# Second experts as three single passes, with their weights' low halves streamed per block

## The chip, the cores and the metric

The program runs on one core of one Trainium2 chip. The metric is the device time of one execution in microseconds; the profiled span is slightly shorter. TensorE, VectorE (DVE), ScalarE (ACT), GpSimd (POOL) and SyncE (SP) each run their own instruction stream; semaphores order them.

## The reference

Two layers of cross attention and mixture of experts over x of 8 x 256 tokens, 256 channels. The last part is what the change is about:

```python
x = x + L0_xattn(layernorm(x), ...)   # 64 sets, top 2
x = x + L0_ffn(layernorm(x), ...)     # 16 experts of 96, top 4, and a shared one
x = x + L1_xattn(layernorm(x), ...)   # 16 heads over 64 context rows
x = x + L1_ffn(layernorm(x), ...)

def L1_ffn(x, w_gate, w1, w2, w3):    # 8 experts, inner width 704, top 2
    router_logits = xf @ w_gate.T
    routing_weights = softmax_integer(router_logits)
    top_w, top_i = jax.lax.top_k(routing_weights, 2)
    top_w = top_w / top_w.sum(axis=-1, keepdims=True)
    combine = jnp.zeros((T, E), xf.dtype).at[jnp.arange(T)[:, None], top_i].add(top_w)
    for e in range(E):
        h = jax.nn.silu(xf @ w1[e].T) * (xf @ w3[e].T)
        out = out + combine[:, e:e + 1] * (h @ w2[e].T)
```

## The kernel before

All tokens (16 tiles of 128 rows) stay in x_sb. Stage by stage: first attention (to about 140 us), first experts (to 384 us), second attention (to 513 us), routing of the second experts (to 550 us), and their blocks (to the end).

**First experts** (up0, down0 from L801). For 4 groups of 512 tokens and 13 chunks of the inner width, TensorE makes up for a chunk and then down for the one before it. Each product is three single passes in the float32r type, by in_parts (L795): high x high, low x high, high x low. ScalarE's silu_group (L583) takes silu of a chunk, VectorE multiplies, and makes the high half of the hidden rows by a cast (L1269) and the low half by subtractions (L1273). The halves of these weights are made once, by a ScalarE copy (L551) and a GpSimd subtraction (L433). Meanwhile SP waits; once this layer is done (b_down) it loads the second experts' weights, 7 of 8 experts at once (L357), the last after the attention no longer uses its place (L360). They lie in wexp, 8 x 4352 columns of fp32 for each of 128 partitions.

**Second experts.** Routing sorts the token rows into 39 blocks of 128, each of one expert; blk_i holds the expert's column offset in wexp, and slot_row the rows. For each block i:
- GpSimd gathers the rows by an indirect DMA into xg (L505); TensorE turns them (turn_slots, L1006), ScalarE copies them to xt1 (copy_slot_rows, L666, semaphore d_xt).
- up1 (L1009): 8 fp32 matmuls of 352 columns on weights at a dynamic column of wexp (d_up).
- ScalarE takes silu (L673), VectorE multiplies into h1 (L1470, d_hidden), TensorE turns h1 (turn_hidden, L1021, d_turned), ScalarE copies it to hT (L679, L681, d_hT).
- down1 (L1030): 6 fp32 matmuls of 256 columns (d_down); VectorE weighs the result (weighted, L1463, d_y); GpSimd adds it to out_rows by an indirect DMA (L513).

The profile shows an fp32 matmul as two records. TensorE's order is written out:

```python
def block_pe(i, k, more=True):
    up1(i, k, expert_of(i))
    if k:
        down1(i - 1, k - 1, expert_of(i - 1))
    if more:
        turn_slots(i + 1, k + 1)
    turn_hidden(i, k)
```

expert_of loads the expert's offset from SBUF into a register (L1043). d_down counts one for each finished down1. SP has nothing to do in this stage: its last wait is for d_added, the count of added blocks.

## Time and profile before

| | |
|---|---|
| median of 3 runs | 907.2 us (904.75 to 908.92) |
| profiled execution | 907.46 us |
| its span | 905.6 us |
| mean granted TensorE clock | 0.913 |
| TensorE busy (matmul) | 804.4 us, 89% |
| TensorE weight loads | 612.7 us, 68% |
| VectorE, ScalarE, GpSimd busy | 399.2, 222.7, 201.6 us |
| DMA moved | 43.19 MB |

The engine rows give busy time over the whole span. Which of them sets the time is another question in each stage; the rows that answer it stand below.

### The profile page before, as it was taken

The numbers are of one execution on the slowest core, as the hardware profiler recorded it, in microseconds if no ns is written. First come the engines' busy times: TensorE is split into PE (matmuls) and PEld (weight loads), VectorE is DVE, ScalarE is ACT, GpSimd is POOL, SyncE is SP. The second block draws the span as 40 slices with busy tenths as digits, with TensorE's granted clock in tenths as the row PEclk, the third lists the DMA queues.
The fourth block names the chain that finished last, engine by engine and source line by source line (L and its number), as shares of the span: only waits on it lengthen the run. The fifth ranks groups of instructions, "written<-read, shape, count | busy, mean of one in ns | idle before, by whom it ended". The sixth has DMA issues, their size and how long they took to land.

```text
span 905.6 us, 12942 instructions
## 1 busy us (share of the span) xinstructions
PE 804.4 (89%) x4238; PEld 612.7 (68%) x4239; DVE 399.2 (44%) x1069; ACT 222.7 (25%) x399; POOL 201.6 (22%) x199
## 2 busy tenths in 40 slices
PE   4948977999999999988898626999999999999995
PEld 4726766888888888776666524666666666666663
DVE  5963775557666566606888571111111111111111
ACT  1422122111111111245555401222222222222221
POOL 3540170000000000161110052233232332323322
PEclk9955557999999999997999757999999999999999
DMA  9600000000000000194000710121121211212111
GB/s 210 251 0 0 1 1 0 1 1 1 1 1 0 0 0 0 63 431 202 2 1 2 245 39 23 24 35 24 34 35 24 35 24 34 35 23 35 24 28 18
DMA packets 23825, 43.19 MB, mean 48 GB/s; under 512 B 7825, under 2 KB 21138, under 8 KB 22386
## 3 DMA queue, kind: packets, MB, share of 16 engines
q1 hardware_dynamic: 16306, 32.55, 10.1%
q0 software_dynamic: 7488, 10.23, 6.9%
q8 instruction: 19, 0.31, 0.1%
q14 instruction: 12, 0.10, 0.0%
HBM read 33.20 MB, written 9.57 MB: 47 GB/s over the span
## 4 chain that ended last, share of the span: by engine, by line
PE 78%; DVE 14%; issue 3%; DMA 2%; POOL 1%; ACT 1%; DVEq 0%; SPq 0%; POOLq 0%; ACTq 0%
PE ps L1017 21%; PE ps L1036 12%; PE ps L797 8%; PE ps L798 8%; PE ps L799 8%; PE ps L1027 3%; DVE arena L1304 2%; PE ps L1006 2%; PE ps L951 2%; DVE t L1141 1%; PE ps L905 1%; PE ps L868 1%; PE ps L738 1%; PE ps L698 1%; PE ps L768 1%
## 5 line engine op out<-in xcount | busy, mean ns | idle before, releaser
L1017 PE MATMUL ps<-wexp,arena 128*128 x624 | 197.2, 469 | 0.6 <-ACT arena L666 0.6
L1017 PEld LDWEIGHTS ps<-wexp,arena 128*128 128x128 f32 x624 | 116.6, 192 | 66.1 <-issue 9.1
L1470 DVE TENSOR_TENSOR arena<-arena,ps 128x704 f32<-128x704 f32 x39 | 34.6, 887 | 244.3 <-ACT arena L673 244.3
L1036 PE MATMUL ps<-wexp,arena 128*128 x468 | 115.1, 387 | 1.0 <-ACT arena L681 1.0
L513 POOL DMA_INDIRECT out_rows<-arena,slot_row x39 | 61.8, 1585 | 231.3 <-DVE arena L1463 231.3
L1036 PEld LDWEIGHTS ps<-wexp,arena 128*128 128x128 f32 x468 | 85.5, 189 | 30.3 <-issue 14.2
L415 POOL TENSOR_TENSOR rstd<-ve,mhalf 128x2 f32 (+1 forms) x32 | 22.9, 714 | 361.1 <-DVE ve L1075 361.1
L797 PE MATMUL ps<-xn_high,gu_high 128*128 (+3 forms) x208 | 92.6, 445 | 0.2
L798 PE MATMUL ps<-xn_low,gu_high 128*128 (+3 forms) x208 | 82.4, 396 | 0.0
L799 PE MATMUL ps<-xn_high,gu_low 128*128 (+3 forms) x208 | 82.3, 395 | 0.0
L591 ACT ACTIVATE wexp<-ps 128x512 f32<-128x512 f32 (+1 forms) x52 | 31.0, 597 | 188.3 <-PE ps L799 188.3
L673 ACT ACTIVATE arena<-ps 128x704 f32<-128x704 f32 x39 | 29.5, 757 | 161.1 <-PE ps L1017 161.1
L797 PE MATMUL ps<-dn_high,h_high 128*128 128x256 f32 (+1 forms) x208 | 59.0, 284 | 3.6 <-DVE h_low L1273 3.6
L1259 DVE TENSOR_TENSOR wexp<-wexp,ps 128x512 f32<-128x512 f32 (+1 forms) x52 | 35.7, 686 | 55.8 <-ACT wexp L591 55.5
L798 PE MATMUL ps<-dn_low,h_high 128*128 128x256 f32 (+1 forms) x208 | 58.8, 283 | 0.0
L799 PE MATMUL ps<-dn_high,h_low 128*128 128x256 f32 (+1 forms) x208 | 58.7, 282 | 0.0
L799 PEld LDWEIGHTS ps<-xn_high,gu_low 128*128 128x128 f32 (+1 forms) x208 | 39.3, 189 | 9.4
L797 PEld LDWEIGHTS ps<-xn_high,gu_high 128*128 128x128 f32 (+1 forms) x208 | 40.2, 193 | 7.9 <-issue 0.8
L798 PEld LDWEIGHTS ps<-xn_low,gu_high 128*128 128x128 f32 (+1 forms) x208 | 39.7, 191 | 8.3
L797 PEld LDWEIGHTS ps<-dn_high,h_high 128*128 128x128 f32 (+1 forms) x208 | 39.6, 191 | 7.0 <-DVE h_low L1273 5.0
L666 ACT ACTIVATE arena<-ps 128x256 f32<-128x256 f32 x39 | 14.9, 383 | 117.4 <-PE ps L1006 117.4
L505 POOL DMA_INDIRECT arena<-xn_rows,slot_row x39 | 38.6, 990 | 22.5 <-issue 11.0
(247 smaller groups left out, 1205.7 us busy)
## 6 DMA issues: line engine op xcount, KB each, us to landing
wexp<-in_wexp SPq DMA_DIRECT2D x8, 2176.0 KB, 21.7
wexp<-in_gu SPq DMA_DIRECT2D x2, 1632.0 KB, 8.8
out_rows<-x_sb SPq DMA_DIRECT2D x1, 2048.0 KB, 15.7
xn_rows<-xmem SPq DMA_DIRECT2D x4, 512.0 KB, 4.6
wexp<-in_dn SPq DMA_DIRECT2D x1, 1664.0 KB, 16.1
x_sb<-in_x SPq DMA_DIRECT2D x1, 1536.0 KB, 8.3
wexp<-in_ctxT SPq DMA_DIRECT2D x4, 256.0 KB
arena<-xn_rows,slot_row POOLq DMA_INDIRECT x39, 2.8
```

Of the source, the lines that this page charges most:

```text
L505: pool.indirect_dma_start(out=xg[:, i % 2, :], out_offset=None, in_=xn_rows, in_offset=bass.IndirectOffsetOnAxis(ap=slot_row[:, i:i + 1], ...
L513: pool.indirect_dma_start(out=out_rows, out_offset=bass.IndirectOffsetOnAxis(ap=slot_row[:, i:i + 1], axis=0), in_=yb[:, i % 2, :], in_off ...
L591: act.activation(sg0[0:rows, c % 2, :], bank(c % 2)[0:rows, :], ACT.Silu).then_inc(b_silu, 1)
L673: act.activation(sg1.rearrange("p (a n) -> p a n", a=2), bank(0, 2).rearrange("p (a n) -> p a n", a=2)[:, :, 0:HALF1], ACT.Silu).then_inc( ...
L797: pe.matmul(out, high, rows_high, start=start, stop=False, skip_group_check=True)
L798: pe.matmul(out, high, rows_low, start=False, stop=False, skip_group_check=True)
L799: return pe.matmul(out, low, rows_high, start=False, stop=stop, skip_group_check=True)
L1017: mm = pe.matmul(bank(2 * part + half)[:, 0:HALF1], xt1[:, k % 2, h, :], wexp[:, bass.ds(expert + col, HALF1)], start=(h == 0), stop=(h == ...
L1027: mm = pe.transpose(bank(4, 2)[0:n, c * P:(c + 1) * P], h1[:, c * P:c * P + n], ident[:, :])
L1036: mm = pe.matmul(bank(6)[:, 0:D], hT[0:n, c, :], wexp[0:n, bass.ds(expert + (KD * W13 + c * D), D)], start=(c == 0), stop=(c == C1 - 1))
L1259: dve.tensor_tensor(hm0[0:rows_, c % 2, :], sg0[0:rows_, c % 2, :], bank(2 + c % 2)[0:rows_, :], ALU.mult).then_inc(b_prod, 1)
L1470: dve.tensor_tensor(h1.rearrange("p (a n) -> p a n", a=2), sg1.rearrange("p (a n) -> p a n", a=2), bank(2, 2).rearrange("p (a n) -> p a n" ...
```

## The change

**Passes.** up1 and down1 of the second experts use in_parts: three float32r passes for each product, with high and low halves of both operands. x_high, x_low and hT_high, hT_low take the places of xt1 and hT: ScalarE copies the high half out of PSUM, VectorE's new low_rows and low_hidden subtract it from what PSUM holds. d_xt is now given by VectorE, and d_xhigh by ScalarE.

**Making the halves.** While the first experts run, the second experts' weights go through SBUF in 68 parts of 512 columns: SP loads a part into one of four places, ScalarE copies it to part_hi (high_part, one or two after each silu), GpSimd subtracts into part_lo (low_part), and SP stores both in device memory, as w_hi_rows and w_lo_rows. For this ScalarE's and GpSimd's loops over groups are written out.

**Using them.** The high halves are loaded where the weights were loaded before, w_hi lying over wexp. The low halves are loaded block by block on SP (load_low): the up part (2816 columns, two places up_low) and four chunks of the down part (1024 columns, two places), and the last two chunks (512 columns, a single place). They lie where x_sb and xmem lay, free by then. x_sb, kT, arena and the rest of the memory plan are moved accordingly, xg and yb into kT's place.

```diff
@@ -42,6 +42,9 @@
 COLS = NBLK + NBLK % 2
 BATCH = 4
 HALF = H // 4 * NK
+PART = 512
+NPART = E1 * WE // PART
+U1 = KD * W13
 
 
 def exp_coefficients(degree=8):
...
@@ -351,13 +373,33 @@
             sp.dma_start(xn_v[:, NT, :], filler).then_inc(fill_done, 16)
             sp.dma_start(rows_v[:, NT, :], filler).then_inc(rest_done, 16)
 
+            w_flat = wexp_in.rearrange("p e c -> p (e c)")
+
+            def load_part(n):
+                if n >= 4:
+                    sp.wait_ge(p_lo, n - 3)
+                sp.dma_start(part_w[:, n % 4, :], w_flat[:, n * PART:(n + 1) * PART]).then_inc(p_in[n % 4], 16)
+            sp.wait_ge(x_new, XA)
+            for n in range(3):
+                load_part(n)
+            for n in range(NPART):
+                if n + 3 < NPART:
+                    load_part(n + 3)
+                sp.wait_ge(p_hi, n + 1)
+                sp.dma_start(w_hi_rows[:, n * PART:(n + 1) * PART], part_hi[:, n % 2, :].bitcast(F32)).then_inc(hi_out[n % 2], 16)
+                sp.wait_ge(p_lo, n + 1)
+                sp.dma_start(w_lo_rows[:, n * PART:(n + 1) * PART], part_lo[:, n % 2, :].bitcast(F32)).then_inc(lo_out[n % 2], 16)
+
             sp.wait_ge(b_down, 4 * C0)
+            for n in range(2):
+                sp.wait_ge(hi_out[n], 16 * (NPART // 2))
+                sp.wait_ge(lo_out[n], 16 * (NPART // 2))
             sp.dma_start(bo_rows, bo1_in.partition_broadcast(P)).then_inc(in_bo, 16)
             for e in range(7):
-                sp.dma_start(wexp[:, e * WE:(e + 1) * WE], wexp_in[:, e, :]).then_inc(in_exp0, 16)
+                sp.dma_start(w_hi[:, e * WE:(e + 1) * WE].bitcast(F32), w_hi_rows[:, e * WE:(e + 1) * WE]).then_inc(in_exp0, 16)
 
             sp.wait_ge(x_new, XC)
-            sp.dma_start(wexp[:, last:last + WE], wexp_in[:, 7, :]).then_inc(in_exp7, 16)
+            sp.dma_start(w_hi[:, last:last + WE].bitcast(F32), w_hi_rows[:, last:last + WE]).then_inc(in_exp7, 16)
 
             sp.dma_start(rows_v[:, 0:NT, :], x_sb[:, :, :]).then_inc(res_done, 16)
 
@@ -368,6 +410,24 @@
             sp.wait_ge(fill_done, 16)
             sp.wait_ge(res_done, 16)
             sp.wait_ge(xn_stored, 16 * NT // 4)
+
+            def load_low(i, k):
+                expert = sp.value_load(blk_i[0:1, i:i + 1], min_val=0, max_val=(E1 - 1) * WE)
+                if k >= 2:
+                    sp.wait_ge(d_up, i - 1)
+                sp.dma_start(up_low[:, k % 2, :].bitcast(F32), w_lo_rows[:, bass.ds(expert, U1)]).then_inc(in_up[k % 2], 16)
+                if k >= 2:
+                    sp.wait_ge(d_down, i - 1)
+                sp.dma_start(down_low[:, 4 * (k % 2):4 * (k % 2) + 4, :].bitcast(F32), w_lo_rows[:, bass.ds(expert + U1, 4 * D)].rearrange(
+                    "p (c d) -> p c d", d=D)).then_inc(in_down[k % 2], 16)
+                if k >= 1:
+                    sp.wait_ge(d_down, i)
+                sp.dma_start(down_low[:, 8:10, :].bitcast(F32), w_lo_rows[:, bass.ds(expert + (U1 + 4 * D), 2 * D)].rearrange(
+                    "p (c d) -> p c d", d=D)).then_inc(in_tail, 16)
+            sp.wait_ge(blk_ready, 1)
+            sp.wait_ge(d_logits, 1)
+            for i in range(NBLK):
+                load_low(i, i)
             sp.wait_ge(d_added, 16 * NBLK)
 
 
@@ -448,7 +508,20 @@
             pool.tensor_tensor(dn_low, dn0, dn_high.bitcast(F32), ALU.subtract).then_inc(w_low, 1)
             for b in range(2, B):
                 low_rows(b)
-            power(2)
+
+            def low_part(n):
+                pool.wait_ge(p_hi, n + 1)
+                if n >= 2:
+                    pool.wait_ge(lo_out[n % 2], 16 * (n // 2))
+                pool.tensor_tensor(part_lo[:, n % 2, :], part_w[:, n % 4, :], part_hi[:, n % 2, :].bitcast(F32),
+                                   ALU.subtract).then_inc(p_lo, 1)
+            for g in range(NG):
+                for n in range(NPART // NG):
+                    low_part(g * (NPART // NG) + n)
+                    if g and n in (2, 5):
+                        power_of(2, 2 * g - 2 + n // 5)
+            power_of(2, B - 2)
+            power_of(2, B - 1)
 
             def diagonal(b, k):
                 if k >= 2:
@@ -591,7 +664,17 @@
                     act.activation(sg0[0:rows, c % 2, :], bank(c % 2)[0:rows, :], ACT.Silu).then_inc(b_silu, 1)
                     if k and c in (9, 11):
                         copy_batch(2, g * 2 - 2 + (c - 9) // 2, 0)
-            each(act, NG, 1, 1, silu_group)
+                    for n in range(g * 17 + c + (c + 2) // 3, g * 17 + min(c + 1 + (c + 3) // 3, 17)):
+                        high_part(n)
+
+            def high_part(n):
+                act.wait_ge(p_in[n % 4], 16 * (n // 4 + 1))
+                if n >= 2:
+                    act.wait_ge(hi_out[n % 2], 16 * (n // 2))
+                    act.wait_ge(p_lo, n - 1)
+                act.activation(part_hi[:, n % 2, :], part_w[:, n % 4, :], ACT.Copy).then_inc(p_hi, 1)
+            for g in range(NG):
+                silu_group(g, g)
 
             act.wait_ge(in_rest, 16 * 5)
 
@@ -663,8 +746,8 @@
 
             def copy_slot_rows(i, k):
                 act.wait_ge(d_xturned, i + 1)
-                act.activation(xt1[:, k % 2, :, :], bank(7)[:, 0:D].rearrange("p (k n) -> p k n", k=KD),
-                               ACT.Copy).then_inc(d_xt, 1)
+                act.activation(x_high[:, k % 2, :, :], bank(7)[:, 0:D].rearrange("p (k n) -> p k n", k=KD),
+                               ACT.Copy).then_inc(d_xhigh, 1)
 
             def block_act(i, k, more=True):
                 act.wait_ge(d_up, i + 1)
@@ -676,9 +759,12 @@
                 if more:
                     copy_slot_rows(i + 1, k + 1)
                 act.wait_ge(d_turned, i + 1)
-                act.activation(hT[:, 0:C1 - 1, :], bank(4, 2)[:, 0:(C1 - 1) * P].rearrange("p (c n) -> p c n", n=P),
+                if k:
+                    act.wait_ge(d_down, i)
+                act.activation(hT_high[:, 0:4, :], bank(4).rearrange("p (c n) -> p c n", n=P),
                                ACT.Copy).then_inc(d_hT, 1)
-                act.activation(hT[0:64, C1 - 1, :], bank(4, 2)[0:64, (C1 - 1) * P:C1 * P], ACT.Copy).then_inc(d_hT, 1)
+                act.activation(hT_high[:, 4, :], bank(5)[:, 0:P], ACT.Copy)
+                act.activation(hT_high[0:64, 5, :], bank(5)[0:64, P:2 * P], ACT.Copy).then_inc(d_hT, 1)
             copy_slot_rows(0, 0)
             each(act, NBLK - 1, 2, 2, block_act)
             block_act(NBLK - 1, 2, False)
@@ -1010,31 +1096,37 @@
                 pe.wait_ge(d_xt, i + 1)
                 if k:
                     pe.wait_ge(d_hidden, i)
+                pe.wait_ge(in_up[k % 2], ((i // 2) * 16 if isinstance(i, int) else (i - k % 2) * 8) + 16)
                 for part in range(2):
                     for half in range(2):
                         for h in range(KD):
                             col = h * W13 + part * I1 + half * HALF1
-                            mm = pe.matmul(bank(2 * part + half)[:, 0:HALF1], xt1[:, k % 2, h, :],
-                                           wexp[:, bass.ds(expert + col, HALF1)], start=(h == 0), stop=(h == KD - 1))
+                            mm = in_parts(bank(2 * part + half)[:, 0:HALF1], x_high[:, k % 2, h, :], x_low[:, k % 2, h, :],
+                                          w_hi[:, bass.ds(expert + col, HALF1)], up_low[:, k % 2, col:col + HALF1],
+                                          h == 0, h == KD - 1)
                 mm.then_inc(d_up, 1)
 
             def turn_hidden(i, k):
                 pe.wait_ge(d_hidden, i + 1)
                 if k:
-                    pe.wait_ge(d_hT, i * 2)
+                    pe.wait_ge(d_hTlow, i * 2)
                 for c in range(C1):
                     n = min(P, I1 - c * P)
                     mm = pe.transpose(bank(4, 2)[0:n, c * P:(c + 1) * P], h1[:, c * P:c * P + n], ident[:, :])
                 mm.then_inc(d_turned, 1)
 
             def down1(i, k, expert):
-                pe.wait_ge(d_hT, i * 2 + 2)
+                pe.wait_ge(d_hTlow, i * 2 + 2)
                 if k:
                     pe.wait_ge(d_y, i)
+                pe.wait_ge(in_down[k % 2], ((i // 2) * 16 if isinstance(i, int) else (i - k % 2) * 8) + 16)
                 for c in range(C1):
                     n = min(P, I1 - c * P)
-                    mm = pe.matmul(bank(6)[:, 0:D], hT[0:n, c, :], wexp[0:n, bass.ds(expert + (KD * W13 + c * D), D)],
-                                   start=(c == 0), stop=(c == C1 - 1))
+                    if c == 4:
+                        pe.wait_ge(in_tail, i * 16 + 16)
+                    mm = in_parts(bank(6)[:, 0:D], hT_high[0:n, c, :], hT_low[0:n, c, :],
+                                  w_hi[0:n, bass.ds(expert + (U1 + c * D), D)],
+                                  down_low[0:n, 4 * (k % 2) + c if c < 4 else 4 + c, :], c == 0, c == C1 - 1)
                 mm.then_inc(d_down, 1)
 
             def expert_of(i):
@@ -1463,7 +1555,21 @@
                 dve.tensor_scalar(yb[:, k % 2, :], bank(6)[:, 0:D], slot_w[:, bass.ds(i, 1)], None,
                                   ALU.mult).then_inc(d_y, 1)
 
-            def block_dve(i, k):
+            def low_rows(i, k):
+                dve.wait_ge(d_xhigh, i + 1)
+                dve.tensor_tensor(x_low[:, k % 2, :, :], bank(7)[:, 0:D].rearrange("p (k n) -> p k n", k=KD),
+                                  x_high[:, k % 2, :, :].bitcast(F32), ALU.subtract).then_inc(d_xt, 1)
+
+            def low_hidden(i, k):
+                dve.wait_ge(d_hT, i * 2 + 1)
+                dve.tensor_tensor(hT_low[:, 0:4, :], bank(4).rearrange("p (c n) -> p c n", n=P),
+                                  hT_high[:, 0:4, :].bitcast(F32), ALU.subtract).then_inc(d_hTlow, 1)
+                dve.wait_ge(d_hT, i * 2 + 2)
+                dve.tensor_tensor(hT_low[:, 4, :], bank(5)[:, 0:P], hT_high[:, 4, :].bitcast(F32), ALU.subtract)
+                dve.tensor_tensor(hT_low[0:64, 5, :], bank(5)[0:64, P:2 * P], hT_high[0:64, 5, :].bitcast(F32),
+                                  ALU.subtract).then_inc(d_hTlow, 1)
+
+            def block_dve(i, k, more=True):
                 dve.wait_ge(d_silu, i + 1)
                 if k:
                     dve.wait_ge(d_turned, i)
@@ -1473,8 +1579,12 @@
                                   ALU.mult).then_inc(d_hidden, 1)
                 if k:
                     weighted(i - 1, k - 1)
+                if more:
+                    low_rows(i + 1, k + 1)
+                low_hidden(i, k)
+            low_rows(0, 0)
             each(dve, NBLK - 1, 4, 2, block_dve)
-            block_dve(NBLK - 1, 4)
+            block_dve(NBLK - 1, 4, False)
             weighted(NBLK - 1, 4)
 
 
```

## Rows read from the trace of the kernel before

**Rows 1.** Two stages: us, busy time and instructions of PE, PEld, DVE, ACT, POOL, PEclk, DMA share, GB/s.

```profile
158.00:384.00 226.00, 221.86 (x1264) 191.54 (x1262) 141.37 (x328) 35.36 (x62) 5.95 (x9) 1.00 0.02 5
562.00:894.50 332.50, 331.46 (x1370) 227.75 (x1371) 52.10 (x76) 76.40 (x153) 94.80 (x73) 1.00 0.18 29
```

**Rows 2.** The chain that ended last, from the page's part 4: shares by line.

```profile
PE ps L1017 21%; PE ps L1036 12%; PE ps L797 8%; PE ps L798 8%; PE ps L799 8%; PE ps L1027 3%; DVE arena L1304 2%; PE ps L1006 2%; PE ps L951 2%; DVE t L1141 1%; PE ps L905 1%; PE ps L868 1%; PE ps L738 1%; PE ps L698 1%; PE ps L768 1%
```

**Rows 3.** That chain in order of time, one block: start us, us, what.

```profile
700.26 0.37 PE ps L1006 x2
700.63 0.66 PE ps L1027 x6
701.28 4.89 PE ps L1017 x16
706.17 2.78 PE ps L1036 x12
```

**Rows 4.** Timeline in the first layer, one chunk: start us, us, engine, line, operation.

```profile
224.25 0.60 ACT L591 ACTIVATE wexp<-ps 128x512 f32<-128x512 f32 x1 [3.81 <-PE ps L799]
...
224.77 0.28 PE L797 MATMUL ps<-dn_high,h_high 128*128 128x256 f32 x1
...
224.89 0.28 PE L798 MATMUL ps<-dn_low,h_high 128*128 128x256 f32 x1
...
226.42 0.39 PE L797 MATMUL ps<-xn_high,gu_high 128*128 x1
...
226.65 0.39 PE L798 MATMUL ps<-xn_low,gu_high 128*128 x1
...
226.77 0.43 DVE L1269 CAST h_high<-wexp 128x512 fp32r<-128x512 f32 x1
...
227.23 0.76 DVE L1273 TENSOR_TENSOR h_low<-wexp,h_high 128x256 fp32r<-128x256 f32 x2
...
228.46 0.28 PE L797 MATMUL ps<-dn_high,h_high 128*128 128x256 f32 x1
```

**Rows 5.** Three transfers by source line: issue duration in ns, and us from issue to landing.

```profile
L343 SPq DMA_DIRECT2D wexp<-in_gu x2: 432/436/439, 20.8 to 21.2; - x2
...
DMA to landing us min/median/max: 7.1/8.8/10.5
...
L360 SPq DMA_DIRECT2D wexp<-in_wexp x1: 328/328/328, 503.6 to 503.6; - x1
...
DMA to landing us min/median/max: 11.0/11.0/11.0
...
DMA to landing us min/median/max: 2.7/2.8/3.0
```

**Rows 6.** Source line L1043, the value load on the PE queue: ns min/median/max.

```profile
L1043 PEldq FUSED_REGOPS  x114: 42/151/168, 551.2 to 891.1; - x114
L1043 PEldq TENSOR_LOAD <-blk_i x78: 296/302/494, 550.7 to 890.7; - x78
```

**Rows 7.** GB/s in 40 slices of 1.5 us from 370 to 430 us, the seven weight loads.

```profile
GB/s 0 0 0 0 0 0 36 174 376 429 406 441 441 418 429 429 441 429 418 440 429 406 441 453 406 441 441 418 441 418 429 371 81 12 11 0 0 0 0 0
```

**Rows 8.** Two stretches with the granted clock, columns as in Rows 1.

```profile
551.80:556.60 4.80, 4.72 (x8) 2.86 (x9) 0.00 (x0) 1.24 (x1) 0.74 (x1) 0.50 0.09 27
385.90:389.40 3.50, 3.50 (x13) 2.94 (x12) 0.00 (x0) 0.99 (x3) 3.50 (x4) 0.51 1.01 433
```

**Rows 9.** Timeline where the block stage begins.

```profile
548.57 0.18 DVE L1456 TENSOR_SCALAR blk_i<-blk 128x39 int32<-128x39 f32 x1
...
551.88 7.35 PE L1017 MATMUL ps<-wexp,arena 128*128 x16 [0.56 <-ACT arena L666]
```

**Rows 10.** Timeline at 40 us: a GpSimd subtraction beside a VectorE copy; then L443 by line.

```profile
40.85 14.11 POOL L433 TENSOR_TENSOR gu_low<-wexp,gu_high 128x3264 fp32r<-128x3264 f32 x2 [7.24 <-ACT gu_high L551]
...
41.75 6.23 DVE L1141 COPY t<-m 128x4 f32<-128x4 f32 x1
...
L443 POOL TENSOR_TENSOR xn_low<-wexp,xn_high x8: 1257/1260/1472, 120.0 to 136.1; 128x512 fp32r<-128x512 f32 x8
```

More of the change, by code:

```diff
@@ L62, in sem @@
             return st.enter_context(nc.semaphore(name))
-        x_sb = sb("x_sb", [P, NT, D])
         late = 5 * WE
@@ L80, in parts_over @@
             return found
+        up_low_mem, down_low_mem = parts_over(("up_low", 0, 2 * U1), ("down_low", 2 * U1, 5 * 2 * D))
+        x_sb = sb("x_sb", [P, NT, D])
         xn_high_mem, = parts_over(("xn_high", 0, KD * NT * P))
         xmem = sb("xmem", [P, NT * D])
-        xn_low_mem, dn_high_mem, h_low_mem, gu_high_mem, gu_low_mem, dn_low_mem, h_high_mem = parts_over(
-            ("xn_low", 0, KD * NT * P), ("dn_high", 5120, C0 * D), ("h_low", 12800, 2 * 512),
-            ("gu_high", 13888, KD * GU0), ("gu_low", late, KD * GU0), ("dn_low", late + KD * GU0, C0 * D),
+        w_hi, = parts_over(("w_hi", 0, E1 * WE))
+        xn_low_mem, dn_high_mem, part_hi_mem, part_lo_mem, h_low_mem, gu_high_mem, gu_low_mem, dn_low_mem, h_high_mem = parts_over(
+            ("xn_low", 0, KD * NT * P), ("dn_high", 5120, C0 * D), ("part_hi", 10496, 2 * PART),
+            ("part_lo", 11520, 2 * PART), ("h_low", 12800, 2 * 512), ("gu_high", 13888, KD * GU0), ("gu_low", late, KD * GU0), ("dn_low", late + KD * GU0, C0 * D),
             ("h_high", late + KD * GU0 + C0 * D + 2048, 2 * 512))
@@ L89, in program @@
         onehot_mem, placed_mem = parts_over(("onehot", 2176, 2 * BATCH * P), ("placed", 3200, 2 * BATCH * 3 * COLS))
+        x_high_mem, x_low_mem, hT_high_mem, hT_low_mem = parts_over(
+            ("x_high", 0, 2 * KD * P), ("x_low", 512, 2 * KD * P), ("hT_high", 2432, C1 * P), ("hT_low", 3200, C1 * P))
         arena = sb("arena", [P, 4224])
@@ L101, in program @@
         xr = view(xmem, 0, NT, D)
+        kT_mem = sb("kT", [P, KD * B * NK])
+        kT = view(kT_mem, 0, KD, B * NK)
         ctxT = view(wexp, 0, KD, B, 2, NK)
@@ L132, in program @@
         xn_low = view(xn_low_mem, 0, KD, NT * P)
+        part_w = view(wexp, 8448, 4, PART)
+        part_hi = view(part_hi_mem, 0, 2, PART)
+        part_lo = view(part_lo_mem, 0, 2, PART)
         sg0 = view(wexp, late + KD * GU0 + C0 * D, 2, 512)
@@ L174, in program @@
         cum = view(arena, 1920, 2, NT, E1)
-        xt1 = view(arena, 0, 2, KD, P)
-        sg1 = view(arena, 512, I1)
-        h1 = view(arena, 1216, I1)
-        hT = view(arena, 2176, C1, P)
-        xg = view(arena, 2944, 2, D)
-        yb = view(arena, 3456, 2, D)
+        x_high = view(x_high_mem, 0, 2, KD, P)
+        x_low = view(x_low_mem, 0, 2, KD, P)
+        sg1 = view(arena, 1024, I1)
+        h1 = view(arena, 1728, I1)
+        hT_high = view(hT_high_mem, 0, C1, P)
+        hT_low = view(hT_low_mem, 0, C1, P)
+        up_low = view(up_low_mem, 0, 2, U1)
+        down_low = view(down_low_mem, 0, 5 * 2, D)
+        xg = view(kT_mem, 0, 2, D)
+        yb = view(kT_mem, 512, 2, D)
         onehot = view(onehot_mem, 0, 2, BATCH, P)
@@ L212, in program @@
         wg1 = sb("wg1", [P, KD, E1])
-        kT = sb("kT", [P, KD, B * NK])
         vbd = sb("vbd", [P, B, H // 2, 2 * HD])
@@ L298, in program @@
         xr_rows, xr_shift = sem("xr_rows"), sem("xr_shift")
+        p_hi, p_lo = sem("p_hi"), sem("p_lo")
+        p_in = [sem(f"p_in{n}") for n in range(4)]
+        hi_out, lo_out = [sem("hi_out0"), sem("hi_out1")], [sem("lo_out0"), sem("lo_out1")]
+        in_up, in_down, in_tail = [sem("in_up0"), sem("in_up1")], [sem("in_down0"), sem("in_down1")], sem("in_tail")
+        d_xhigh, d_hTlow = sem("d_xhigh"), sem("d_hTlow")
+        w_hi_rows = nc.dram_tensor("w_hi_rows", (P, E1 * WE), F32, kind="Internal").ap()
+        w_lo_rows = nc.dram_tensor("w_lo_rows", (P, E1 * WE), F32, kind="Internal").ap()
         xn_rows = nc.dram_tensor("xn_rows", ((NT + 1) * P, D), F32, kind="Internal").ap()
```

## The prediction

> **What bounds the kernel now.** I read the stages first. [rows 1] set the long middle stage, 158 to 384 us (first expert layer, already written as three single passes), beside the block stage of the second experts, 562 to 894.5 us. In both TensorE is busy nearly all the time at the full granted clock; in the block stage its busy time is 331 of 332 us while DMA engines are busy only 18%. The chain that ended last [rows 2] names L1017 (up) and L1036 (down) ahead of everything. So this stage is bound by TensorE, and its waits tell nothing about transfers, because none of its matmuls waits for weights: they all lie in SBUF. One block, read from the chain in order of time [rows 3], is 0.37 (slot rows turned) + 0.66 (hidden turned) + 4.89 (up) + 2.78 (down) = 8.70 us, 39 times. The change puts transfers into this loop, so what the page calls an idle resource (DMA) is where I look next.
>
> **Part 1, the passes.** Before, an fp32 matmul of 352 columns is two records; 16 records make 4.89 us with a gap of about 0.16, and 12 records of 256 columns make 2.78. The single-pass price is read in the first layer [rows 4]: 256 columns, 224.89 - 224.77 = 0.12 us; 512 columns, 226.65 - 226.42 = 0.23 us. The line between them gives 0.12 + 0.11 x 96 / 256 = 0.16 for 352 columns. Up becomes 8 x 3 = 24 of these, 3.84 us: 0.9 saved. Down becomes 6 x 3 = 18 x 0.12 = 2.16, with 0.15 for its gap 2.3: 0.45 saved. Every pass brings its own weight load, as in the first layer, and there the 0.12 pace holds with them. Taken alone these are 1.35 us a block.
>
> **Part 2, more steps in the block.** The low half of the slot rows is made by VectorE between the ScalarE copy and up; 256 elements cost 0.38 us by the pair of L1273 [rows 4], with signalling about 0.45, and this lies on the path between turning and up. The hidden low halves lie beside up(i+1) and are done before down(i). Without any wait for weights a block would be 8.70 - 0.9 - 0.45 + 0.45 = 7.8 us. ScalarE and VectorE stay far below that.
>
> **Part 3, where the low halves come from.** This decides. Follow SP's queue in order. In load_low(i) the tail (chunks 4 and 5 of down) has one buffer, so its DMA waits for d_down >= i, which is the end of down(i-1). Queued behind that wait on SP is the whole of load_low(i+1), with the up half for block i+1. TensorE's order is up(i), down(i-1), turn_slots(i+1), turn_hidden(i), up(i+1). So the up half of block i+1, though its buffer has been free since the end of up(i-1), is issued only when down(i-1) has ended, call it T, and up(i+1) would be ready at T + 1.5 us. Double buffering gives nothing. The rest of the time is exposed:
> - SP from T to the issue of the up half: wake-up and address about 0.2, the issue of the tail 0.33 (L360's row in [rows 5]), the value load 0.30 + 0.15 and its registers [rows 6], taken from TensorE's queue where SP has no such row, and the next address: 1.3 us in all (bounds 1.1 and 1.5).
> - The up half is 128 x 11,264 bytes = 1.44 MB. At 431 GB/s, the rate of the long weight load [rows 7], it takes 3.35 us. From issue to landing there is a fixed part too. Nearest in size and kind is L343: 1.67 MB in 7.1 us at the least, 3.9 of it transfer at that rate, so 3.2 fixed. L360 gives 11.0 - 5.2 = 5.8 as the upper end, and the gather of 128 KB (2.8 us, 0.3 transfer) gives 2.5 as the lower [rows 5]. I take 3.2, and 0.55 for sharing the engines with the gather and the adding store, which hold them for 18% of 8.7 = 1.6 us a block [rows 1] just after T. Landing: 7.1 us (bounds 5.85 and 10.65).
> - 0.1 until TensorE starts. The turning and the low rows (1.5 us) are hidden under this.
>
> The wait is thus 1.3 + 7.1 + 0.1 = 8.5 us from T. The down half and the tail are issued around the up half and are there before down.
>
> The Trainium skill, page "DMA: Bandwidth & Descriptors", section "Anatomy of one DMA — SWDGE (gpsimd) path", puts a DMA's fixed cost at about 2.0 us on GpSimd's path. These loads go over SP's, and L343 shows 3.2; by the page's figure the sum below would be 37 x 1.2 = 44 us smaller.
>
> **Part 4, the clock.** TensorE then does nothing for some 7 us in each block. What idle time does to the granted clock is seen at the first block [rows 8]: after a thin stretch it is at 0.50 (1.2 GHz) and stays there for 4.8 us of gapless matmuls before it returns to 1.00; at 385.9 us another half-clock stretch lasts 3.5 us. Bounds for a cold start are 3.5 / 2 = 1.75 and 4.8 / 2 = 2.4 us lost; I take 2.2. That each of the 37 waits brings a cold start is my reading of these two places; a wait repeated with this period is not in the trace, which leaves zero as the lower end: 37 x 2.2 = 81 us less.
>
> The Trainium skill, page "TensorE: Matmul & The Clock Gate", section "HAM oscillation — how this bites in real kernels", speaks against this change: in a loop that waits for a transfer between bursts of matmuls, it says, each round starts at the low clock again. By it the term of 2.2 us a block stands; what this trace has of such a loop is only the two places above.
>
> **Part 5, the sum of the blocks.** Period 8.5 + 3.84 + 2.2 + 2.3 = 16.8 us against 8.70: +8.1 us. It applies from block 2 to 38, 37 times: +301 us. The first two loads are free of the chain, but load_low(0) can't start before blk_i is there at 548.6, while up(0) begins at 551.9 now [rows 9]; with the same landing it begins near 557.5 and ends near 563.5, where it ends at 559.2 now (551.88 + 7.35): 4.3 later, 0.5 for low rows, 1.35 back from the shorter passes of up(1) and down(0): +3.5. The last block makes its low hidden half in the open, two VectorE steps: +1.
>
> **Part 6, making the halves beside the first layer.** There are 68 parts of 512 columns: a ScalarE copy (0.60, as L591), a GpSimd subtraction (1.26, L443) and three DMAs of 256 KB each. Engines: 68 x 0.6 = 41 us on ScalarE, busy for 35 of 226 us; 68 x 1.26 = 86 us on GpSimd, nearly idle there; 53.5 MB in 226 us = 237 GB/s against 431. All fit, so cover exists. What can hurt is order. GpSimd holds up VectorE: the tiny copy of L1141 took 6.23 us beside the subtraction of L433 [rows 10]. Lay one part into a chunk [rows 4]: silu ends at 224.85, copy until 225.45, subtraction until 226.76, and VectorE's cast comes at 226.77. A single part just passes. In the 16 chunks with two parts the second holds the cast until 228.0, h_low's first half is ready at 228.9 in place of 227.6, and down needs it at 228.46: 0.45 us, 16 times: +7 us. Bounds: 0, and each of the 68 stalling by 0.4, 28 us. The power steps of L415 and ScalarE's and GpSimd's waits for stores two parts back have more than a chunk of room. SP waits for the last stores before loading the 7 high halves, but these 36 us end near 420 and are needed at 551. The high halves are as many bytes as the weights before.
>
> **The sum.** The profiled execution took 907.5 us (span 905.6); the median of the three runs is 907.2, so nothing is shifted. 907.5 + 301 + 3.5 + 1 + 7 = 1220 us.
>
> **The rivals.**
> - A, the loads are hidden after all (my reading of the order on SP is wrong, or the wait is met early). For it: 2.23 MB a block need 5.2 us and 1.6 for gather and add, below 7.8. Against: the wait for d_down stands ahead of the next load in one queue, and even a 128 KB gather needs 2.8 us to land. It decides where the up half lands before T + 1.5; break-even with 8.70 is T + 2.4. Blocks of 7.8: 907.5 - 37 x 0.87 + 11.5 = 887 us. This is the side opposite to my forecast. 4%.
> - B, the wait is as told, but the clock holds: 1220 - 81 = 1139 us. For it: 6 us of dense work in each period. 14%.
> - C, the clock never returns: dense stretches are short. Passes at half clock are 24 x 0.293 + 18 x 0.213 = 10.9 us, period 8.5 + 10.9 + 0.15 = 19.5, +400 us: 1320. Against: the returns after 3.5 and 4.8 us of work. 8%.
> - D, making the halves becomes the bound of the first layer, by waits for landed stores on ScalarE in front of silu: 1 us in each of 52 chunks: 1220 + 45 = 1265. 8%.
>
> **How the numbers follow.** My forecast, 1220, 66%. Its own range goes with the landing and SP: fixed part 2.5 and no sharing give a period shorter by 1.25 + 0.2, 54 us less: 1166; fixed part 5.8 gives 2.6 more, 96 us: 1316; sharing in full would add 39. The range takes in B in its main part and C: 1125 to 1345. Differences under 0.5% (4.5 us) can't be told from none here. Only A is faster: 0.04; the same within 0.5%: 0.01; slower: 0.95.
>
> **What would show each step.** The block period from VectorE's weighted rows (L1463 before): 16 to 18 us. Up's first matmul waits for the DMA into up_low, about 7 us long, issued within 2 us after down's last matmul; the in_down and in_tail waits near zero. Single passes at 0.16 and 0.12 us where the clock is full. The granted clock near 0.5 at each start of up. First layer longer by under 30 us. Wrong: a period under 9 us (A), up waiting for VectorE instead, or a clock of 1.00 through the blocks (B).

## The result and the profile after

| | before | changed kernel |
|---|---|---|
| median | 908.1 us (904.8 to 911.2) | 1231.1 us (1229.7 to 1233.0) |
| ratio | | 1.356 (1.351 to 1.361) |
| span of the profiled execution | 905.6 us | 1230.3 us |
| mean granted TensorE clock | 0.913 | 0.796 |

From the page of the changed kernel: engines busy, granted clock and DMA share in 40 slices, the chain that ended last by engine and by line, and the low up half's issues.

```profile
PE 824.9 (67%) x4784; PEld 715.6 (58%) x4785; DVE 482.3 (39%) x1225; ACT 260.2 (21%) x506; POOL 290.8 (24%) x267
...
PEclk9655699999999899857767887777776777777776
DMA  9201266666666800425344434444334443444333
...
PE 54%; DMA 24%; DVE 12%; issue 4%; SPq 3%; POOL 1%; ACT 1%; DVEq 0%; POOLq 0%; ACTq 0%
DMA up_low<-w_lo_rows 23%; PE ps L883 15%; PE ps L884 13%; PE ps L885 13%; DVE arena L1396 1%; SPq L415 1%; SPq L425 1%; PE ps L1037 1%; DVE t L1233 1%; PE ps L991 1%; PE ps L784 1%; PE ps L824 1%; PE ps L1000 1%; PE ps L854 1%; PE ps L954 1%
...
up_low<-w_lo_rows SPq DMA_DIRECT2D x39, 1408.0 KB, 7.5
```

TensorE's share of the span fell from 89% to 67%, the granted clock of the slices in the second half is 0.6 to 0.9, and 23% of the chain is the transfer into up_low. Before, the chain [rows 2] had no weights' transfer in it. One block of the stage, from the timeline (TensorE's matmuls and SP's issues; L883 to L885 are the three passes, L1092 turns the slot rows, L418 issues the up half, L425 the tail):

```profile
801.48 0.28 PE L885 MATMUL ps<-w_hi,hT_low 64*128 x1
...
801.68 0.44 PE L1092 MATMUL ps<-ident,kT 128*128 128x128 f32 x2
...
801.92 0.33 SPq L425 DMA_DIRECT2D down_low<-w_lo_rows  x1
...
803.00 0.33 SPq L418 DMA_DIRECT2D up_low<-w_lo_rows  x1
...
810.23 0.66 PE L883 MATMUL ps<-w_hi,x_high 128*128 x1 [7.46 <-DMA up_low<-w_lo_rows]
...
810.68 0.50 PE L884 MATMUL ps<-up_low,x_high 128*128 128x352 f32 x1
...
810.98 0.50 PE L885 MATMUL ps<-w_hi,x_low 128*128 x1
...
814.79 0.32 PE L884 MATMUL ps<-up_low,x_high 128*128 128x352 f32 x1
...
814.95 0.32 PE L885 MATMUL ps<-w_hi,x_low 128*128 x1
...
816.18 0.28 PE L884 MATMUL ps<-down_low,hT_high 128*128 128x256 f32 x1
...
816.29 0.29 PE L885 MATMUL ps<-w_hi,hT_low 128*128 x1
...
818.49 0.44 PE L1092 MATMUL ps<-ident,kT 128*128 128x128 f32 x2
```

Down's last pass starts at 801.48. With 0.12 us for it, the pace of the passes, down ends at 801.6, which is T (the modelled end of its record is 801.76). SP, which stood at the wait for d_down, issues the tail at 801.92 and the up half at 803.00. TensorE turns the rows of the next step and then stands 7.46 us. Its passes begin at 810.23, first 0.29 to 0.30 us apart, from 814.8 on 0.16, and down's are 0.12 apart. The next turning starts at 818.49: 16.81 us for a block, against 8.70 [rows 3]. Over the stage the mean of the 37 gaps between VectorE's weighting rows, the last short one left out, is 17.18 us (8.70 before).

The granted clock over that block, in the columns of [rows 1]: waiting, first 4 us of passes, the rest.

```profile
801.70:810.20 8.50, 1.07 (x9) 0.81 (x8) 1.99 (x5) 1.30 (x4) 2.57 (x2) 0.85 0.82 263
810.20:814.20 4.00, 3.97 (x13) 3.98 (x14) 0.00 (x0) 0.00 (x0) 0.00 (x0) 0.50 0.17 65
814.20:818.50 4.30, 4.30 (x31) 4.03 (x30) 0.89 (x1) 0.76 (x1) 0.00 (x0) 0.97 0.00 0
```

Over the 37 blocks of the period the means are: 1.42 us from T to the issue of the up half, 7.51 from there to its landing (the moment its data is there), 0.18 until up's first pass, 5.73 until down's first pass and 2.34 until the next T, 17.18 together.

What the DMA engines do while the up half of this block is under way, and the landing of the tail (L425), which SP issues first:

```profile
803.00:810.00 7.00, 0.00 (x0) 0.00 (x0) 1.08 (x3) 0.73 (x3) 2.34 (x2) 0.83 0.95 306
...
DMA to landing us min/median/max: 2.5/2.6/7.3
```

The engines are 95% busy and move 306 GB/s, 2.14 MB in the 7.00 us; the up half is 1.44 MB of that. The rest is the tail, a part of the down half, the gather and the adding store.

And who waited, over the whole run: SP's queue, and TensorE (us in total, times, longest).

```profile
SPq L425 <- PE ps L885: 576.1, 38, 19.1
...
PE ps L883 <- DMA up_low<-w_lo_rows: 298.3, 38, 8.7
```

Where the stage lies: VectorE's weighting (L1555) with its first and last start, and the moment blk_i is known.

```profile
L1555 DVE TENSOR_SCALAR kT<-ps,slot_w x39: 482/484/484, 578.7 to 1221.3; 128x256 f32<-128x256 f32 x39
...
L1548 DVE TENSOR_SCALAR blk_i<-blk x1: 183/183/183, 555.1 to 555.1; 128x39 int32<-128x39 f32 x1
```

The 324.7 us of span divide so. blk_i is known at 555.1 where it was 548.6 [rows 9]: +6.5. The first weighting comes 8.9 us later than before (569.8 there), so +2.4 more. Then 37 x (17.185 - 8.702) = +313.9, and +1.9 in the last block (6.81 against 4.89 between its last two weightings).

### The profile page after: what moved, and what is told of

Its sections match the earlier page's. It is cut to its first block, busy times and chain, and to the rows that moved or that the text cites. A ratio compares the mean times of both kernels' runs of the same rounds, so it can differ in the third digit from the quotient of the medians.

```text
span 1230.3 us, 15270 instructions
## 1 busy us (share of the span) xinstructions
PE 824.9 (67%) x4784; PEld 715.6 (58%) x4785; DVE 482.3 (39%) x1225; ACT 260.2 (21%) x506; POOL 290.8 (24%) x267
## 4 chain that ended last, share of the span: by engine, by line
PE 54%; DMA 24%; DVE 12%; issue 4%; SPq 3%; POOL 1%; ACT 1%; DVEq 0%; POOLq 0%; ACTq 0%
DMA up_low<-w_lo_rows 23%; PE ps L883 15%; PE ps L884 13%; PE ps L885 13%; DVE arena L1396 1%; SPq L415 1%; SPq L425 1%; PE ps L1037 1%; DVE t L1233 1%; PE ps L991 1%; PE ps L784 1%; PE ps L824 1%; PE ps L1000 1%; PE ps L854 1%; PE ps L954 1%
## 5 line engine op out<-in xcount | busy, mean ns | idle before, releaser
L883 PE MATMUL ps<-w_hi,x_high 128*128 x312 | 137.7, 441 | 298.3 <-DMA up_low<-w_lo_rows 298.3
L883 PEld LDWEIGHTS ps<-w_hi,x_high 128*128 128x128 f32 x312 | 84.0, 269 | 308.6 <-issue 308.6
L884 PE MATMUL ps<-up_low,x_high 128*128 128x352 f32 x312 | 129.2, 414 | 0.0
L885 PE MATMUL ps<-w_hi,x_low 128*128 x312 | 126.6, 406 | 0.0
L516 POOL TENSOR_TENSOR part_lo<-wexp,part_hi 128x512 fp32r<-128x512 f32 x68 | 89.3, 1323 | 135.3 <-ACT part_hi L675 129.7
L883 PE MATMUL ps<-xn_high,gu_high 128*128 (+3 forms) x208 | 93.1, 448 | 0.1
L884 PEld LDWEIGHTS ps<-up_low,x_high 128*128 128x128 f32 x312 | 84.5, 271 | 0.0
L885 PE MATMUL ps<-xn_high,gu_low 128*128 (+3 forms) x208 | 82.8, 398 | 0.0
L885 PEld LDWEIGHTS ps<-w_hi,x_low 128*128 128x128 f32 x312 | 82.5, 264 | 0.0
L883 PE MATMUL ps<-w_hi,hT_high 128*128 x234 | 70.7, 302 | 1.9 <-DVE hT_low L1569 1.9
L884 PE MATMUL ps<-down_low,hT_high 128*128 128x256 f32 x234 | 66.6, 285 | 0.0
L885 PE MATMUL ps<-w_hi,hT_low 128*128 x234 | 66.5, 284 | 0.0
L883 PE MATMUL ps<-dn_high,h_high 128*128 128x256 f32 (+1 forms) x208 | 61.3, 295 | 6.2 <-DVE h_low L1365 6.2
L885 PE MATMUL ps<-dn_high,h_low 128*128 128x256 f32 (+1 forms) x208 | 58.6, 282 | 0.0
```

Source lines behind the costliest of these rows:

```text
L516: pool.tensor_tensor(part_lo[:, n % 2, :], part_w[:, n % 4, :], part_hi[:, n % 2, :].bitcast(F32), ALU.subtract).then_inc(p_lo, 1)
L883: pe.matmul(out, high, rows_high, start=start, stop=False, skip_group_check=True)
L884: pe.matmul(out, high, rows_low, start=False, stop=False, skip_group_check=True)
L885: return pe.matmul(out, low, rows_high, start=False, stop=stop, skip_group_check=True)
```

## The experiments

The kernels of e1 to e4 start from the changed kernel, e5 from the one before, e6 and e7 from e1, e8 and e9 from e7. "Period" is the mean of the 37 gaps as above.

| run | median us | ratio to before | period us | span us |
|---|---|---|---|---|
| changed kernel | 1231.1 | 1.356 | 17.18 | 1230.3 |
| e1_order | 890.9 | 0.981 (0.976 to 0.985) | 8.00 | 890.0 |
| e2_no_stream | 883.5 | 0.973 (0.969 to 0.977) | 7.82 | 877.9 |
| e3_warm | 1161.1 | 1.278 (1.272 to 1.285) | 15.33 | 1159.2 |
| e4_half_up | 1161.9 | 1.279 (1.272 to 1.286) | 15.31 | 1160.8 |
| e5_make_only | 914.4 | 1.008 (1.0055 to 1.0105) | 8.70 | 913.0 |
| e6_one_block_lead | 910.6 | 1.006 (1.002 to 1.009) | 8.43 | 907.9 |
| e7_slots_early | 878.7 | 0.968 (0.965 to 0.972) | 7.67 | 875.9 |
| e8_second_part_later | 876.7 | 0.969 (0.964 to 0.974) | 7.58 | 870.7 |
| e9_slots_early_no_stream | 860.3 | 0.945 (0.939 to 0.952) | 7.31 | 861.0 |

**e1_order: the same loads in another order.** The theory is that the order on SP exposes the load; the first rival is that the bytes do.

```diff
-            for i in range(NBLK):
-                load_low(i, i)
+            load_up(0)
+            load_down(0)
+            load_tail(0)
+            load_up(1)
+            load_down(1)
+            load_up(2)
+            for i in range(1, NBLK):
+                load_up(i + 2)
+                load_tail(i)
+                load_down(i + 1)
```

load_low is cut into its three loads, each with its own wait: load_up(i + 2) waits for d_up >= i + 1, load_tail(i) and load_down(i + 1) for d_down >= i; past the last block nothing is loaded.

> The same bytes and buffers; only SP's order changes: the up half for block i+2 is issued when up(i) has ended, ahead of the waits for down(i-1), then the tail of block i and the four down chunks of block i+1. Theory (the order of the queue exposes the load): the up half has 11 us of lead and lands before it is needed, the block period falls from 17.2 to 7.8 us, the clock stays full: 1230 - 37 x 9.3 = 885 us, up to 905 if gather, add and the 2.23 MB disturb each other (6.8 of 7.8 us of the DMA engines). Rival (the bytes bound the block): the period stays above 12 us and the time above 1040 us.

Measured 890.9 us, 340 less than the changed kernel and 17 less than the kernel before (ratio 0.981, clear of 1 by its interval). The timeline of one block: down's first pass, SP's issues of an up half and of a tail, and up's first pass.

```profile
704.72 0.28 PE L906 MATMUL ps<-w_hi,hT_high 128*128 x1
...
705.05 0.33 SPq L427 DMA_DIRECT2D up_low<-w_lo_rows  x1
...
707.59 0.33 SPq L432 DMA_DIRECT2D down_low<-w_lo_rows  x1
...
708.90 0.42 PE L906 MATMUL ps<-w_hi,x_high 128*128 x1 [0.46 <-DVE x_low L1583]
```

The up half is issued at 705.05, a third of a microsecond after up has ended (704.72), 2.5 us ahead of the tail that waits for down. The stage by 600 to 850 us, and what TensorE waited for from 580 to 860:

```profile
600.00:850.00 250.00, 235.33 (x1562) 217.07 (x1561) 89.08 (x186) 63.88 (x156) 79.78 (x62) 1.00 0.94 311
...
PE ps L906 <- DVE x_low L1583: 14.3, 35, 0.5
PE ps L906 <- DMA down_low<-w_lo_rows: 1.9, 5, 1.1
```

The clock is 1.00, and no wait for up_low is left in these blocks. With the same bytes and buffers the period is 8.00 instead of 17.18 us, so the order of the waits was the cause and the bytes were not. What TensorE still waits for is x_low, 35 times 0.41 us: the low rows on the path. The DMA engines are 94% busy, more than the expected 6.8 of 7.8 us.

**e2_no_stream: the passes alone.** The loads, load_low's waits and those for in_up, in_down and in_tail are gone, and the low passes read the resident high halves.

```diff
-                                          w_hi[:, bass.ds(expert + col, HALF1)], up_low[:, k % 2, col:col + HALF1],
+                                          w_hi[:, bass.ds(expert + col, HALF1)], w_hi[:, bass.ds(expert + col, HALF1)],
...
-                                  down_low[0:n, 4 * (k % 2) + c if c < 4 else 4 + c, :], c == 0, c == C1 - 1)
+                                  w_hi[0:n, bass.ds(expert + (U1 + c * D), D)], c == 0, c == C1 - 1)
```

> Leaves out the streaming: the low passes read the resident high halves in place of the low ones, so the products are not the reference's; passes, weight loads, low rows and the making of the halves stay. It measures the price of passes and low rows alone. Theory: a block of 7.8 us (8.70 - 0.9 - 0.45 + 0.45), 1230 - 346 - 2 = 882 us. Rival (TensorE's queue or VectorE's low rows cost more than I put, so the passes gain nothing): blocks of 8.7 us, 914 us.

```profile
600.00:850.00 250.00, 238.56 (x1602) 221.64 (x1601) 91.93 (x192) 65.84 (x160) 82.04 (x64) 1.00 0.21 34
```

Period 7.82 us, 883.5 us: the sum of the saved passes and the added low rows held to 0.02 us. By parts (means) it is 1.54 us for the two turnings with the low rows, 3.94 for up and 2.34 for down. Beside e1 this puts what the streaming costs once it is well ordered at 0.18 us a block.

**e3_warm: the clock's part.** TensorE is kept busy during the wait.

```diff
                 turn_hidden(i, k)
+                if k and more:
+                    pe.wait_ge(d_y, i)
+                    for _ in range(55):
+                        pe.matmul(bank(6)[:, D:2 * D], w_hi[:, 0:P], w_hi[:, 0:D], start=True, stop=True, skip_group_check=True)
```

> As the changed kernel, with 55 idle passes of 256 columns (0.12 us each, 6.6 us) on a free half of bank 6 after turn_hidden, so that TensorE works while it waits for the up half. They end before the load lands. Theory (a cold start costs 1.9 us a block): the granted clock is 1.00 through the blocks and the period 15.3 in place of 17.2 us, 1160 us. Rival (the cold start costs nothing, the transfer sets the period alone): 1230 us. If the idle passes overrun the load, longer than 1230.

The stage from 600 to 850 us, first of e3, then of the changed kernel:

```profile
600.00:850.00 250.00, 231.75 (x1726) 223.45 (x1724) 46.87 (x97) 33.68 (x81) 41.17 (x32) 1.00 0.50 162
...
600.00:850.00 250.00, 134.17 (x726) 126.77 (x727) 40.24 (x84) 28.79 (x70) 36.01 (x28) 0.76 0.45 147
```

The granted clock is 1.00 where it was 0.76, the period 15.33 in place of 17.18: 1.85 us a block, 70 us in all. Of this, 1.75 us lie in up itself (5.73 us in the changed kernel, 3.98 here) and 0.1 in a landing that was 0.1 us shorter. The time from T to up's first pass stays (9.01 us, 9.11 in the changed kernel). The cold start is thus a cost of its own, on top of the transfer.

**e4_half_up: the bytes' part.** From block 2 on only the first half of the up part's columns is loaded.

```diff
-                sp.dma_start(up_low[:, k % 2, :].bitcast(F32), w_lo_rows[:, bass.ds(expert, U1)]).then_inc(in_up[k % 2], 16)
+                width = U1 if k < 2 else U1 // 2
+                sp.dma_start(up_low[:, k % 2, 0:width].bitcast(F32), w_lo_rows[:, bass.ds(expert, width)]).then_inc(in_up[k % 2], 16)
```

> Loads only the first half of the up part's columns (704 KB in place of 1408 KB) from block 2 on, the other half stays that of the first two blocks, so the products are not exact. Theory (landing is a fixed part plus bytes at 431 GB/s): 1.67 us less a block, 37 times, 1168 us. Rival (the landing is fixed cost and waiting behind other queues): no less than 1215 us. Rival (bytes at half that rate): 1107 us.

Issue and landing of the halved load, then of the full one:

```profile
L419 SPq DMA_DIRECT2D up_low<-w_lo_rows x39: 332/333/368, 557.0 to 1131.1; - x39
...
DMA to landing us min/median/max: 4.5/5.5/9.6
...
L418 SPq DMA_DIRECT2D up_low<-w_lo_rows x39: 332/333/368, 556.4 to 1198.6; - x39
...
DMA to landing us min/median/max: 6.1/7.5/9.6
```

1161.9 us, 69 less; 1.87 us a block. Medians of the landing are 5.5 and 7.5 us: 704 KB cost 2.0 us, which is 360 GB/s and not 431. The line through both leaves 3.5 us that don't go with the size of this load. That is not a fixed cost of a DMA: the other transfers of the block are in it, as the 2.14 MB moved during the landing of 1.44 MB show. The tail, issued when the engines are nearly idle, lands in 2.6 us; less 0.6 us for 256 KB at 431 GB/s, about 2.0 us are left as an estimate of the fixed part.

**e5_make_only: one part alone.** The making of the halves beside the first layer (SP's load_part loop and its stores, high_part, low_part, the loops written out), on the kernel before.

> The kernel before with one part of the change alone: the halves are made beside the first layer and stored, and nobody uses them; the blocks are those of before. Theory (16 double chunks stall by 0.45 us, 7 us in all): 907.5 + 7 = 914 us, the first layer ending 7 us later. Rival D of the prediction: 950 us. Rival (hidden altogether): 907 us.

914.4 us, the expected 914, with the blocks at 8.70 as before. This part costs 0.8%.

**e6_one_block_lead: how much lead is enough.**

```diff
             for i in range(1, NBLK):
-                load_up(i + 2)
                 load_tail(i)
                 load_down(i + 1)
+                load_up(i + 2)
```

> e1 with the up half of block i+2 issued behind the tail and the down chunks, so one wait later: at T + 1.8 in place of T - 2.3, T being the end of down(i-1). It says how much lead the load needs. Theory: it lands 8 to 9 us after its issue, at T + 9.8 to 10.8, and is needed at T + 9.1, so about 1 us is exposed in a block: period 9.0 us, 928 us. Rival (any lead of a block is enough): 891 us as e1. Rival (bytes near the bound of the engines are slowed as soon as they bunch): above 960 us.

910.6 us: neither the expected 928 nor the 891 of "any lead is enough". TensorE's waits from 580 to 860 us and the landing of the up half:

```profile
PE ps L906 <- DMA up_low<-w_lo_rows: 27.0, 24, 1.9
PE ps L906 <- DVE x_low L1583: 3.8, 9, 0.5
...
DMA to landing us min/median/max: 5.9/8.4/9.4
```

In 24 of some 33 blocks up waits 1.1 us for its half, but 10 of the 14 us that low rows cost in e1 disappear under these waits, so only 0.43 us a block is new. I had taken every block to be exposed and counted nothing against it. Put directly behind the other loads the up half is late by about a microsecond; that is the edge. Its eight runs spread from 907 to 922 us, so the reading rests on the period. In e6 the up half still stands behind the wait for down, as in the changed kernel, but it is the half of block i+2 and not of block i+1: that one block of lead is worth 320 of the 340 us, and the place ahead of the wait the last 20.

**e7_slots_early: the low rows off the path.**

```diff
                 up1(i, k, expert_of(i))
+                if more:
+                    turn_slots(i + 1, k + 1)
                 if k:
                     down1(i - 1, k - 1, expert_of(i - 1))
-                if more:
-                    turn_slots(i + 1, k + 1)
                 turn_hidden(i, k)
...
+                if more:
+                    low_rows(i + 1, k + 1)
                 if k:
                     weighted(i - 1, k - 1)
-                if more:
-                    low_rows(i + 1, k + 1)
```

> e1, and turn_slots(i+1) stands ahead of down(i-1) on TensorE, and low_rows(i+1) ahead of weighted(i-1) on VectorE. So the copy and the low rows lie beside down. Theory (the low rows stand on the path between turning and up): 0.4 us less in each block, 37 x 0.4 = 15 us, 876 us. Rival (the DMA engines, 6.8 us busy in a block, bind as soon as it gets shorter): 885 us or more.

878.7 us, near the expected 876. The period fell by 0.33 us to 7.67, short of the 7.4 that e2's 7.82 less the 0.41 us of low rows would be.

**e9_slots_early_no_stream: what holds e7.** As e7, with the edit of e2.

> e7 without the streaming: as in e2 the low passes read the high halves, so the products are not the reference's. e7's blocks took 7.67 us on average and the DMA engines were 96% busy. Theory (the transfers now bind a part of the blocks): without them the block is 7.3 us, 37 x 0.35 = 13 us less than e7, 865 us. Rival (e7's blocks are bound by TensorE, and the low rows' wait gave only 0.33 us): 7.6 us a block, 877 us.

From 600 to 850 us, e7 and then e9:

```profile
600.00:850.00 250.00, 241.49 (x1627) 225.63 (x1626) 90.67 (x196) 63.29 (x163) 84.06 (x65) 1.00 0.97 324
...
600.00:850.00 250.00, 248.11 (x1693) 234.29 (x1692) 94.39 (x203) 66.01 (x169) 85.34 (x66) 1.00 0.22 35
```

Without streaming the block takes 7.31 us and the DMA share falls from 0.97 to 0.22. In e7 the transfers therefore cost 0.36 us a block; they cost 0.18 in e1, where the block was longer. What TensorE waits for in e7 from 580 to 860 us, one such wait, and the landing of the tail (L432) in e7:

```profile
PE ps L906 <- DMA down_low<-w_lo_rows: 9.1, 15, 1.2
...
607.76 0.38 PE L906 MATMUL ps<-w_hi,hT_high 128*128 x1 [1.17 <-DMA down_low<-w_lo_rows]
...
DMA to landing us min/median/max: 2.6/6.0/7.2
```

All 15 waits stand at down's thirteenth pass, the first of chunk 4, whose low weights are the tail; its start lies 0.43 us behind the twelfth's on average, and 0.12 in e9. The four chunks with two places land 3.8 us or more before down begins. So 0.31 of the 0.36 us is the tail, with its single place: SP can issue it only at T, and in e7 it stands behind the up half issued about 3 us earlier and lands in 6.0 us, where in the changed kernel, ahead of the up half, it took 2.6. In e6, where the tail is also ahead of the up half, no pass waits for down_low. A second place for the tail, or the tail first in e7, was not tried.

**e8_second_part_later: the stall in the first layer.**

```diff
             def low_part(n):
                 pool.wait_ge(p_hi, n + 1)
+                if n in second:
+                    pool.wait_ge(b_hidden, 2 * second[n] + 2)
```

Here second maps the later part of each chunk with two parts to that chunk's number, so its subtraction waits for the chunk's hidden rows.

> e7, and in the 16 chunks of the first layer with two parts GpSimd starts the second subtraction only when VectorE has made the hidden low halves of that chunk. Theory (that subtraction holds up the cast and through it down): the first layer ends 6 to 7 us earlier, 870 us. Rival (the stalls come from the first part or from ScalarE's and SP's waits): as e7, within 2 us.

A chunk with two parts in the changed kernel: GpSimd's two subtractions, VectorE's cast and two h_low, TensorE's load that waits for them; and that wait over the run.

```profile
232.58 2.77 POOL L516 TENSOR_TENSOR part_lo<-wexp,part_hi 128x512 fp32r<-128x512 f32 x2 [3.21 <-ACT part_hi L675]
...
233.77 0.43 DVE L1361 CAST h_high<-wexp 128x512 fp32r<-128x512 f32 x1
...
234.23 1.73 DVE L1365 TENSOR_TENSOR h_low<-wexp,h_high 128x256 fp32r<-128x256 f32 x2
...
235.68 0.19 PEld L883 LDWEIGHTS ps<-dn_high,h_high 128*128 128x128 f32 x1 [0.35 <-DVE h_low L1365]
...
PEld ps L883 <- DVE h_low L1365: 15.1, 26, 1.9
```

The same wait in e8:

```profile
PEld ps L911 <- DVE h_low L1393: 7.9, 10, 1.9
```

Two h_low take 1.73 us where they take 0.76 [rows 4]: the first stands until GpSimd's second subtraction is over, while the cast of this chunk is not held (0.43 us, as before). In other chunks it is: over the layer 14 of the 52 casts take more than 0.5 us, up to 1.57, and 16 of the 104 h_low take 1.4 to 1.5 us. In the kernel before no cast and no h_low takes more than 0.5. With the later start the waits fall from 15.1 to 7.9 us. Down's passes in the first layer span, from first start to last, 230.6 us in the kernel before, 237.2 in the changed one and 232.8 in e8. So 4.4 of the 6.5 us come from the second parts. In e8 17 casts and 6 h_low still take more than 0.5 us; whether they are the last 2 us is not shown. The expected 6 to 7 us and 870 us were not reached: by its median e8 isn't told from e7 (876.7 and 878.7 us, ranges overlapping), and the saving stands on the trace of that layer alone.

## Why the prediction was right, step by step

The forecast was 1220 us, the measured median 1231, inside the range of 1125 to 1345.

- **What bounds it.** Right, including that the idle DMA engines [rows 1] were the place to look at. SP's wait for down (576 us in total) and TensorE's for up_low (298 us) are the two sides of the told order; e1 shows it by changing nothing but the order of the loads.
- **The period.** The forecast's terms give 8.5 + 3.84 + 2.2 + 2.3 = 16.84 us, measured 9.11 + 5.73 + 2.34 = 17.18. The 0.34 us are +0.12 (SP), +0.41 (landing), +0.08 (start of up), -0.31 (clock and passes of up) and +0.04 (down), 13 us over the stage.
- **Passes.** 0.16 and 0.12 us as read from [rows 4]. The block without waits for weights, forecast 7.8, is 7.82 in e2.
- **SP from T to the issue of the up half.** Forecast 1.3, measured 803.00 - 801.6 = 1.4 us. Taking the value load's price from TensorE's queue [rows 6] was sound: the chain in that block gives SP 0.27 + 0.15 us for it.
- **Landing.** Forecast 7.1 (3.2 fixed, 3.35 transfer, 0.55 sharing), measured 7.0 in the block shown, 7.5 in the median, 9.6 at most. The total was nearly right and its parts were not, so that the near hit is in part luck. The 3.2 us came from one load at the start of the program, where the tail's row gives about 2.0 (2.6 less 0.6). The 0.55 us of sharing counted the gather and the adding store alone, and left out the tail ahead of the up half and the down half behind it, in the same queue. As an estimate, 2.0 us and 431 GB/s for all the 2.14 MB moved meanwhile give 7.0 us. No run separates the fixed part from the sharing. (The upper bound of the landing, 10.65, should by its own terms be 5.8 + 3.35 + 1.6 = 10.75.)
- The Trainium skill (page "DMA: Bandwidth & Descriptors", section "Anatomy of one DMA — SWDGE (gpsimd) path") gives a fixed cost of about 2.0 us for GpSimd's path; with the forecast's sharing that is an estimate of 5.9 us for the landing. The 2.0 us that the tail's row leaves on SP's path agree with it, and what was short in that estimate is the sharing. The prediction had preferred its 3.2.
- **Clock.** Forecast 2.2 us a block; e3 gives 1.85, of which 1.75 in up itself. Each up starts at 0.50 and returns to full clock after some 4 us (814.2 - 810.2 in the block shown). That repeated waits do what the first block showed [rows 8] was the step that rested on least. It held: in each of the 37 blocks up took 5.22 to 6.72 us, against 3.94 in e2. The page "TensorE: Matmul & The Clock Gate" of the Trainium skill (section "HAM oscillation — how this bites in real kernels") describes this loop.
- **Start and end of the stage.** Forecast +3.5 and +1, measured +2.4 and +1.9.
- **First layer.** Forecast +7, measured +6.5 in the changed kernel, and 6.4 us between the medians in e5. The total was near and the second parts were the larger share: e8 takes away 4.4. What is held up was told too narrowly. The prediction had the cast stand in each of the 16 chunks with two parts; in the trace it is the cast in some chunks and h_low in others. The stall on h_low, an operation with both inputs in SBUF beside a GpSimd subtraction that reads SBUF (1.73 us for two, against 0.76), agrees with the Trainium skill, page "SBUF — State Buffer", section "Who interferes with whom".
- **Rivals.** A (hidden, 887) did not happen, but e1 is its world, with 890.9 against the 887 worked out for it: what separates them is the order of waits and loads in one queue. B (clock holds, 1139) is e3's world, 1161: e3's period is 15.33 where B's terms give 14.64, and of the 0.69 us 0.31 is the landing, 0.12 SP, 0.08 the start of up and 0.18 the passes. C (never returns) is excluded by the return after 4 us and D (first layer as the bound) by e5.

## What to carry to other kernels

In a queue that both waits and issues, a second buffer is worth what the waits ahead of its load allow: write down for each load the event that frees its buffer and the event that stands before it in the queue, and begin with the order of the former. Here the wait for a buffer of 256 KB that stood ahead of a load of 1408 KB cost 340 of 1231 us, and one block of lead gave back 320 of them. Then look at the time each load has until it is needed: in e7 the tail with its single place had become the late one, behind a load that had more than a block of lead. Price a load on a matmul's path with its landing, the other transfers under way at the time, the issuing engine's steps and the cold clock together (1.4 + 7.5 + 1.9 us here), not by its bytes over the bandwidth (3.35 us).

## What the runs showed of the hardware

Beyond what the first trace had told: a load of 256 KB on SP's queue landed in 2.6 us (median of the tail in the changed kernel) with the engines nearly idle, and in 6.0 us (e7) behind a load of 1408 KB. The 1408 KB load landed in 7.5 us and with half the bytes in 5.5, and in the block shown engines 95% busy moved 306 GB/s meanwhile, where a long row of loads moved 431 GB/s [rows 7]. And with 0.94 to 0.97 of the DMA engines' time busy, at 311 to 324 GB/s, well ordered loads still cost TensorE only 0.18 us of an 8.0 us block (e1 against e2) and 0.36 us of a 7.7 us one (e7 against e9).
